# Group norm, neighbourhood-attention projections and first-head loads in one stage

**Profiler page.** One profiled execution on the slowest core, in us unless ns is written; L12 is line 12 of the kernel. 1 busy time (PEld: TensorE's weight loads), 2 busy tenths in 40 slices (PEclk: granted clock), 3 DMA queues, 4 the chain that ended last, 5 costly groups with the idle time before them and its releaser, 6 DMA issues. The chain is left out here.

```text
span 2446.7 us, 46128 instructions; the slowest of 8 cores (2437.0 to 2446.7 us)
## 1 busy us (share of the span) xinstructions
PE 2112.7 (86%) x15633; PEld 1316.6 (54%) x15633; DVE 1628.9 (67%) x4046; ACT 1373.5 (56%) x3073; POOL 1145.2 (47%) x1034
## 2 busy tenths in 40 slices
PE   4599999736999999999999999999486996899993
PEld 2477777434555555555555555555145554455542
DVE  4587788454777778787877778785234663677852
ACT  4288888412566666666666666666122552366661
POOL 2111211001799999889999999999202002000000
PEclk9799999756899999999999999999675996699995
DMA  4222222022111212031221212010303000121101
GB/s 154 66 44 42 50 48 48 3 49 61 22 39 53 52 40 66 13 80 26 60 50 40 65 40 59 20 53 17 98 6 68 1 1 15 22 28 29 27 21 26
DMA packets 100801, 104.20 MB, mean 43 GB/s; under 512 B 71140, under 2 KB 89286, under 8 KB 97302
## 3 DMA queue, kind: packets, MB, share of 16 engines
q1 hardware_dynamic: 100566, 101.24, 18.4%
HBM read 44.34 MB, written 26.63 MB: 29 GB/s over the span
## 5 line engine op out<-in xcount | busy, mean ns | idle before, releaser
L1561 DVE TENSOR_REDUCE a_part_max<-a_psM 128x1 f32<-128x448 f32 (+1 forms) x1600 | 982.8, 671 | 308.6 <-PE a_psM L1427 307.8
L1534 ACT ACTIVATE a_prob<-a_psS 128x448 f32<-128x448 f32 (+1 forms) x1800 | 821.8, 540 | 365.3 <-PE a_psS L1441 360.3
L1441 PE MATMUL a_psS<-a_QS,a_KS 97*128 97x448 f32 (+1 forms) x1800 | 675.7, 392 | 10.1 <-DMA a_QS<-a_neg 6.2
L1427 PE MATMUL a_psM<-a_KS,a_QS 96*128 96x448 f32 (+1 forms) x1792 | 661.6, 391 | 26.0 <-DVE a_part_max L1561 13.6
L1335 POOL TENSOR_TENSOR a_sums<-a_sums,a_prob 128x448 f32<-128x448 f32 x448 | 523.0, 1167 | 64.3
L1335 POOL TENSOR_TENSOR a_sums<-a_prob 128x448 f32<-128x448 f32 x448 | 510.8, 1161 | 33.3 <-ACT a_prob L1534 33.3
L1441 PEld LDWEIGHTS a_psS<-a_QS,a_KS 97*128 97x128 f32 x1800 | 339.1, 190 | 267.8 <-ACT a_prob L1534 142.9
L1427 PEld LDWEIGHTS a_psM<-a_KS,a_QS 96*128 96x128 f32 (+1 forms) x1792 | 336.0, 192 | 118.1 <-DVE a_part_max L1561 75.3
L1456 PE MATMUL a_psO<-a_prob,a_V 128*32 128x448 f32 (+1 forms) x3456 | 398.8, 544 | 0.0
L512 ACT ACTIVATE na_S<-na_S,na_low 112x280 f32<-112x280 f32 x448 | 223.4, 524 | 60.8 <-DVE na_low L544 58.3
L446 PE MATMUL na_psT<-ident,na_S 112*100 112x112 f32 (+1 forms) x1344 | 203.4, 264 | 17.2 <-ACT na_probT L500 12.8
(11 more groups left out here) (288 smaller groups left out, 1920.2 us busy)
## 6 DMA issues: line engine op xcount, KB each, us to landing
scratch_a_part<-a_O SPq DMA_DIRECT2D x56, 224.0 KB
a_sides<-scratch_a_part SPq DMA_DIRECT2D x8, 1568.0 KB, 7.6
scratch_na_qk<-np_parts SPq DMA_DIRECT2D x14, 448.0 KB, 2.6
na_QS<-scratch_na_qk SPq DMA_DIRECT2D x64, 98.0 KB
na_KS<-scratch_na_qk SPq DMA_DIRECT2D x64, 98.0 KB
a_KS<-a_k_hi SPq DMA_DIRECT2D x16, 392.0 KB
a_QS<-a_q_hi SPq DMA_DIRECT2D x16, 392.0 KB
scratch_a_den<-a_D SPq DMA_DIRECT2D x224, 1.8 KB
```

What stands on the lines that cost most here:

```text
L1427: mm = pe.matmul(psM[0:QC, bank + i, 0:KB], QS[u % qk.bufs][SPLIT_ROWS, QC * c:QC * (c + 1)], KS[u % qk.bufs][SPLIT_ROWS, KB * kb:KB * (kb ...
L1441: pe.matmul(psS[:, n % RING, 0:TB], KS[u % qk.bufs][r, P * c:P * (c + 1)], QS[u % qk.bufs][r, TB * s:TB * (s + 1)], start=True, stop=True) ...
L1534: act.activation(prob[:, n % PROBS, :], psS[:, n % RING, 0:TB], ACT.Exp, scale=scale).then_inc(exp_done, 1)
L1561: dve.tensor_reduce(part_max[0:QC, seg[0] % 2, at:at + len(pairs)], psM[0:QC, bank:bank + len(pairs), 0:KB], AX.X, ALU.max).then_inc(item_ ...
```

**Old kernel.**

| what | before |
|---|---|
| median of 3 runs | 2444.9 us (2444.01 to 2446.96) |
| profiled execution: its own time | 2448.47 us |
| profiled execution: span of the slowest core | 2446.7 us |
| spans of the 8 cores | 2437.0 to 2446.7 us |
| PE busy | 2112.7 us, 86% |
| DVE busy | 1628.9 us, 67% |
| ACT busy | 1373.5 us, 56% |
| POOL busy | 1145.2 us, 47% |

**Task.**

```python
x = x + _L0_conv_ref(_gn(x), ...)      # group norm, then 7x7 neighbourhood attention (the stages changed)
x = _L1_conv_ref(x, ...)
t = _to_tokens(x)
t = t + _L2_attn_ref(_ln_t(t), ...); t = t + _L2_ffn_ref(_ln_t(t), ...)
t = t + _L3_attn_ref(_ln_t(t), ...); t = t + _L3_ffn_ref(_ln_t(t), ...)

def _gn(v, G=32, eps=1e-05):           # v: (2, 64, 56, 56)
    g = v.reshape(B_, G, C_ // G, H_, W_)
    m = jnp.mean(g, axis=(2, 3, 4), keepdims=True)
    s = jnp.var(g, axis=(2, 3, 4), keepdims=True)
    return ((g - m) / jnp.sqrt(s + eps)).reshape(v.shape)

def _L0_conv_ref(x, w_qkv, b_qkv, rpb, w_proj, b_proj):   # K = 7, 8 heads of 8
    qkv = xh @ w_qkv.T + b_qkv
    q, k, v = qkv[0] * scale, qkv[1], qkv[2]
    attn = einsum(q, k of the 7x7 window) + bias
    a = softmax(attn); out = einsum(a, v of the window)
    return out @ w_proj.T + b_proj
```

**Change tried.** Three stages become one and a part of the next. There is no Taug: the products for q and k read T itself, 64 rows of one batch, in two products per job (q and k, 64 columns each), and the bias is added by ScalarE and VectorE in one instruction each, with the batches alternating between jobs. The scale of q is multiplied into the weights, and q's order by tiles comes from the product's access pattern. X comes in two DMAs; ScalarE squares X with the mean as its bias; the Sqrt table is loaded early. Values are interleaved with the jobs from the fifth on. POOL does every memset, the window copies and the first head's bias; seven stores can be on their way instead of four. The mask, the first bias lines and the first head's q and k are loaded inside this stage, whose end waits for both batches' loads.

```diff
--- before.py
+++ after.py
@@ -105,148 +105,187 @@
-def load_and_group_norm(nc, core, x_in, consts, gains):
+def normalise_and_project(nc, core, x_in, consts, gains, wqk, wv, qk, V_all, QS, KS, mask, mask_in, gathered, first_lines,
+                          first_bias, first_loads):
+    scale = -float(C // HEADS) ** -0.5
+    JB, JR, V_BANKS, PER = 4, 7, 4, TILES_X // 2
+    VW = HEADS * VN_NA
+    jobs = [(b, j) for j in range(NB) for b in range(B)]
+    fills = range(0, len(V_BLOCKS), PER)
+    EARLY = 4
+    WX = N // 2
+    def rows_in(n):
+        return min(VY, HH - V_BLOCKS[n][0])
     with ExitStack() as ctx:
+        stored = [sem(f"stored{i}") for i in range(JR)]
+        col, pairs = sb("col", [P, 8]), sb("pairs", [P, P])
+        wqks, qk_bias, wvs = sb("wqk", [P, P]), sb("qk_bias", [P, 1]), sb("wv", [P, B * VW])
+        bias = sb("bias", [KX * VY, PER * B * VW])
+        windows = sb("windows", [P, TILES_X, HH * KX])
+        parts = core.room[:, 0:JR * 2 * TB].bitcast(F32R).rearrange("p (i r n) -> p i r n", i=JR, r=2)
+        psJ = ctx.enter_context(nc.psum_tensor("np_psJ", [P, JB, 512], F32))
+        psV = ctx.enter_context(nc.psum_tensor("np_psV", [P, V_BANKS, 512], F32))
...
         @block.sync
         def _(sp):
...
+            x_rows = x_in.rearrange("b c h w -> (b c) (h w)")
+            for i in range(2):
+                sp.dma_start(X[:, WX * i:WX * (i + 1)], x_rows[:, WX * i:WX * (i + 1)]).then_inc(x_here[i], 16)
             sp.dma_start(pairs[:], consts["pair_mean"]).then_inc(pair_mean, 16)
             for b in range(B):
...
+                sp.dma_start(wqks[rows(b), :], wqk[0:C, :]).then_inc(w_here, 16)
+            sp.dma_start(qk_bias[:], bass.AP(wqk.tensor, C * P, [[1, P], [1, 1]])).then_inc(w_here, 16)
             sp.dma_start(bias[:], bass.AP(wv.tensor, C * VW, [[0, KX * VY], [0, PER * B], [1, VW]])).then_inc(bias_here, 16)
             sp.wait_ge(wv_cleared, 1)
             for b in range(B):
                 sp.dma_start(wvs[rows(b), VW * b:VW * (b + 1)], wv[0:C, :]).then_inc(wv_here, 16)
+            sp.dma_start(mask[:], mask_in).then_inc(first_here, 16)
+            sp.dma_start(gathered[:].rearrange("p y x -> p (y x)"), first_lines).then_inc(first_here, 16)
+            sp.dma_start(core.ident[:], consts["ident"]).then_inc(loaded, 16)
+            sp.dma_start(core.chan_mean[:], consts["chan_mean"]).then_inc(loaded, 16)
+            for b in range(B):
+                for k, gain in enumerate(gains):
+                    sp.dma_start(core.gains[rows(b), k:k + 1], gain).then_inc(loaded, 16)
             for n, (b, j) in enumerate(jobs):
                 sp.wait_ge(lo_done, n + 1)
                 sp.dma_start(qk[b, :, :, block_of(j)].rearrange("a r n -> r a n"),
                              parts[:, n % JR].bitcast(F32)).then_inc(stored[n % JR], 16)
             for i in range(JR):
                 sp.wait_ge(stored[i], 16 * len(jobs[i::JR]))
+            sp.wait_ge(qk_cleared, 2 * B)
+            for b in range(B):
+                for dst, lines in first_loads(b):
+                    sp.dma_start(dst, lines).then_inc(qk_loaded, 16)
+            sp.wait_ge(loaded, 16 * (2 + B * len(gains)))
+            sp.wait_ge(qk_loaded, 128 * B)
+        @block.gpsimd
+        def _(pool):
+            pool.memset(core.eps[:], 1e-5).then_inc(eps_set, 1)
+            pool.memset(wvs[:], 0.0).then_inc(wv_cleared, 1)
+            for x in (*QS, *KS):
+                pool.memset(x[:].bitcast(F32), 0.0).then_inc(qk_cleared, 1)
+            for n, (y, x) in enumerate(V_BLOCKS):
+                if y + VY > HH:
+                    pool.memset(V_all[:, B * VW * n:B * VW * (n + 1)], 0.0).then_inc(v_cleared, 1)
+            pool.memset(V_all[:, B * VW * len(V_BLOCKS):], 0.0).then_inc(v_cleared, 1)
+            pool.wait_ge(normed, 2)
+            for t, x in enumerate(FIRST_X):
+                pool.tensor_copy(windows[:, t, :].rearrange("p (y x) -> p y x", x=KX),
+                                 T[:].rearrange("p (y x) -> p y x", x=WW)[:, :, x:x + KX]).then_inc(windowed, 1)
+            pool.wait_ge(act_done, 1)
+            pool.wait_ge(first_here, 16 * 2)
+            for op in first_bias(pool):
+                op.then_inc(bias_made, 1)
+        @block.vector
+        def _(dve):
+            for i in range(2):
+                dve.wait_ge(x_here[i], 16)
+                dve.tensor_reduce(col[:, i:i + 1], X[:, WX * i:WX * (i + 1)], AX.X, ALU.add).then_inc(part_done, 1)
+            dve.wait_ge(pe_done, 1)
+            dve.tensor_scalar(col[:, 2:3], psV[:, 0, 0:1], -1.0, None, ALU.mult).then_inc(dve_done, 1)
+            dve.wait_ge(w_here, 16 * (B + 1))
+            dve.tensor_scalar(wqks[:, 0:C], wqks[:, 0:C], scale, None, ALU.mult).then_inc(scaled, 1)
+            dve.tensor_scalar(qk_bias[0:C, :], qk_bias[0:C, :], scale, None, ALU.mult).then_inc(scaled, 1)
+            dve.wait_ge(act_done, 2)
+            dve.reciprocal(col[:, 5:6], col[:, 4:5]).then_inc(dve_done, 1)
+            dve.wait_ge(dve_done, 2)
+            for i in range(2):
+                dve.tensor_scalar(T[:, WX * i:WX * (i + 1)], X[:, WX * i:WX * (i + 1)], col[:, 2:3], col[:, 5:6],
+                                  ALU.add, ALU.mult).then_inc(normed, 1)
+            def lower(n):
+                dve.wait_ge(hi_done, n + 1)
+                if n == 0:
+                    dve.wait_ge(scaled, 2)
+                dve.scalar_tensor_tensor(parts[:, n % JR, 1, :], psJ[:, n % JB, 0:TB], qk_bias[:], parts[:, n % JR, 0, :].bitcast(F32),
+                                         ALU.add, ALU.subtract).then_inc(lo_done, 1)
+            def take_values(k):
+                first = fills[k]
+                r = slice(0, KX * rows_in(first))
+                if k == 0:
+                    dve.wait_ge(v_cleared, TILES_X + 1)
+                    dve.wait_ge(bias_here, 16)
+                dve.wait_ge(v_ready, k + 1)
+                dve.tensor_tensor(V_all[r, B * VW * first:B * VW * (first + PER)], psV[r, k % V_BANKS, 0:B * VW * PER],
+                                  bias[r, :], ALU.add).then_inc(v_copied, 1)
+            for n in range(len(jobs)):
+                lower(n)
+                if n >= EARLY:
+                    take_values(n - EARLY)
+            for k in range(len(jobs) - EARLY, len(fills)):
+                take_values(k)
+        @block.scalar
+        def _(act):
+            act.wait_ge(eps_set, 1)
+            act.activation(col[:, 6:7], core.eps[:], ACT.Sqrt)
+            act.wait_ge(dve_done, 1)
+            act.activation(R[:], X[:], ACT.Square, bias=col[:, 2:3], accum_out=col[:, 3:4]).then_inc(act_done, 1)
+            act.wait_ge(pe_done, 2)
+            act.activation(col[:, 4:5], psV[:, 1, 0:1], ACT.Sqrt, bias=core.eps[:]).then_inc(act_done, 1)
+            act.wait_ge(scaled, 2)
+            for n in range(len(jobs)):
+                act.wait_ge(qk_ready, n + 1)
+                if n >= JR:
+                    act.wait_ge(stored[n % JR], 16 * (n // JR))
+                act.activation(parts[:, n % JR, 0, :], psJ[:, n % JB, 0:TB], ACT.Identity, bias=qk_bias[:]).then_inc(hi_done, 1)
         @block.tensor
         def _(pe):
-            pe.wait_ge(w_here, 16)
-            for n, (b, j) in enumerate(jobs):
...
+            pe.wait_ge(pair_mean, 16)
+            for i in range(2):
+                pe.wait_ge(part_done, i + 1)
+                mm = pe.matmul(psV[:, 0, 0:1], pairs[:], col[:, i:i + 1], start=(i == 0), stop=(i == 1))
+            mm.then_inc(pe_done, 1)
+            pe.wait_ge(act_done, 1)
+            pe.matmul(psV[:, 1, 0:1], pairs[:], col[:, 3:4], start=True, stop=True).then_inc(pe_done, 1)
+            def project(n):
+                b, j = jobs[n]
+                if n >= JB:
+                    pe.wait_ge(lo_done, n - JB + 1)
+                if block_of(j).stop > WX:
+                    pe.wait_ge(normed, 2)
+                here = T[rows(b), block_of(j)]
+                pe.matmul(psJ[0:C, n % JB, 0:TB], wqks[rows(b), 0:C], here.rearrange("p (y t x) -> p t y x", t=TILES_X, x=QX),
+                          start=True, stop=True)
+                pe.matmul(psJ[C:P, n % JB, 0:TB], wqks[rows(b), C:P], here, start=True, stop=True).then_inc(qk_ready, 1)
+            def make_values(k):
+                first = fills[k]
+                if k == 0:
+                    pe.wait_ge(wv_here, 16 * B)
+                    pe.wait_ge(windowed, TILES_X)
                 if k >= V_BANKS:
                     pe.wait_ge(v_copied, k - V_BANKS + 1)
@@ -256,42 +295,17 @@
                                    windows[:, FIRST_X.index(x), KX * y:KX * (y + rows_in(first))], wvs[:],
                                    start=True, stop=True)
                 mm.then_inc(v_ready, 1)
-
-        @block.scalar
...
+            pe.wait_ge(scaled, 1)
+            pe.wait_ge(normed, 1)
+            for n in range(len(jobs)):
+                project(n)
+                if n >= EARLY:
```

(114 more changed lines are left out.)

34 lines of the change are left out of this document (13 added, 21 removed).

**Outcome.** The edit saved 1.3% of the run time.

The changed kernel took 2420.77 us (median of 4, 2410.69 to 2466.47) against 2444.45 us before (median of 4), a ratio of 0.9866 with a 95% interval of 0.9833 to 0.9899: by the ratio 33 us less (25 to 41). One execution of the changed kernel (2466.47 us), and the profiled one of the kernel with the copies put back, ran at a lower granted clock on one die or both; the ratios and means here leave such out, and of the latter profile only the first 93 us are read.

What follows compares the result with a forecast made beforehand. A chain of stages, with no engine full, was taken to bound the kernel where the change acts. Scores starting near 75 us instead of 107.16 save 32 us: 2444.9 - 32 = 2413 us, range 2402 to 2425.

Steps and rivals of the forecast that it cites:

- The copy and one barrier are worth about 13 us.: Between norm and first product: removing the Taug copy and one barrier saves about 13 us.
- The norm gets about 6 us quicker, T's first half is there at 16.5 us.: Norm: one pass of 1.85 us, two table loads and a later reduction start go; T whole at 17.4 us.
- Putting the loads of mask, bias and first head under the values helps.: End of the merged stage: these loads run under the value fills, coming off the chain before the scores; no separate size.
- The loads take 20 us.: After the last job's store, near 51 us: 16 loads of 98 KB at 79 GB/s take 20 us, to about 71.
- Two 64-column products side by side keep a job near 1.5 us, 21 us in all.: q and k jobs on PE: two passes over 448 columns each, their products running beside each other.
- The last job ends at 48 us, the fills between 58 and 71, the scores begin near 75.: Merged stage: ten fills among the jobs, 34 fills costing 17 to 33 us; scores near 75 instead of 107.16 us.
- The rest of the kernel is unchanged.: Behind the scores' start: nothing changes, 2444.9 - 32 = 2413; slower only if attention runs at the lower clock, about 2460.
- The memsets.: Before the values: the change removes PE's stop from 61 to 68 us behind VectorE's clearing.

**Why the prediction came true, and where its steps missed.**

The forecast was 2413 us (2402 to 2425), 32 us less than before. Measured were 2420.77 us as a median, 24 us less, and 0.9866 (0.9833 to 0.9899) as a ratio, which is 33 us (25 to 41). The time fell because the neighbourhood attention begins earlier: its scores begin at 71.7 us instead of 105.0 in the mean over the cores, at 78.0 instead of 107.9 on the latest core.

**The main cause is that the products no longer wait for a copy of the normed tensor and a stage boundary.** In the kernel before TensorE stood from the end of the norm at 23.03 us until 35.93 for the copy, the barrier and the weights behind it. In the changed kernel the first product comes at 18.61 us, 0.2 us after the half of T that it reads. In the mean over the cores the first product comes 17.7 us earlier, the last fill (a PSUM tile of values) 26.7 us earlier, and the scores 33.3 us earlier. So more than half of the gain stands in front of the first product. Another 9.0 us are won between it and the last fill, and 6.6 between the last fill and the scores, as the loads are then already under way.

Runs with parts put back agree. With the norm in a stage of its own again, with its two DMA copies and the weights loaded after it, the kernel took 0.9959 of the time before: 23 of the 33 us were gone, and the scores began 24.4 us later than in the changed kernel. With the two copies alone put back, and the products waiting for them, it took 0.9918, 13 us more than the changed kernel, and the scores began 12.5 us later. The first product was nearly as late there (32.1 us in the mean) as with the whole boundary (33.0), in part because the copies, beside the early loads, landed only after 9.7 to 12.1 us instead of 7.6. The other 10 us came behind it: the values waited 3.8 to 9.8 us for weights ordered behind the boundary, and all cores ran slow products. With mask, bias and first-head loads all put back behind the stage the kernel took 0.9908, 10 us more. The two intervals overlap, so the time alone does not show a loss; the scores' begin, 9.5 us later in the mean, does.

Step by step:

- *The copy and one barrier are worth about 13 us.* That is what they took in the kernel before (12.9 us). Put back into the changed kernel, the boundary cost more, 23 us, since the values there wait for late weights too, which in the old order they did not.
- *The norm gets about 6 us quicker, T's first half is there at 16.5 us.* This term was too large. In the mean over the cores T was whole at 18.6 us instead of 22.7, 4.1 us earlier; on the slowest core its first half was there at 18.4. The second half of X arrived late (VectorE waited 0.94 us for it on that core), so that the group's mean was known only 0.5 us earlier than before.
- *Putting the loads of mask, bias and first head under the values helps.* Half of this step failed. With q and k alone loaded after the stage again the kernel took 0.9872, no different from 0.9866. They can't be loaded before the last job is stored, at 53 us on the slow cores. There are then only 10 us of values to hide some 20 us of loads, and in the merged stage all 16 must land where the old order waited for the first 8. The mask and bias lines, which depend on nothing, are the loads that pay: 6.4 of the 9.5 us in the begin of the scores.
- *The loads take 20 us.* They took 21, from their issue at 53.6 us to the last packets at about 75; they started later than the 51 us forecast. The core's 16 DMA engines were 43% busy from 54 to 78 us, at 67 GB/s. The Trainium skill, page "DMA: Bandwidth & Descriptors", section "Why a DMA increments its semaphore by 16 and not by 1", says that a DMA is spread over the largest number of engines up to 16 that divides the slowest dimension of both its sides, which for loads of 8 rows would be 8 engines. At most half of the 16 would then be busy, and the 43% agrees with that.
- *Two 64-column products side by side keep a job near 1.5 us, 21 us in all.* They do start together (18.61 and 18.61 us). But a job between two fills took 1.7 us at the low clock and under 1 us at the high one, and of the first four jobs two ran at a time, one of each batch, about 0.8 us a job at the low clock. The misses pull in opposite directions.
- *The last job ends at 48 us, the fills between 58 and 71, the scores begin near 75.* 49.4, 64 and 78.0 us on the slowest core. (With a fill at 0.49 us the sum gives 60, not 58.) The jobs were summed at the low clock, and on five cores this was so. On three it was not: their last job starts at 36 to 37 us, and they begin the scores at 62 to 70. That the slowest core came so near the sum is partly luck, as the first product was 2 us late, and the mis-sized jobs evened out to 1.4 us.
- *The rest of the kernel is unchanged.* In the mean over the cores it nearly is: the stage of the scores takes 341.2 us instead of 338.4, and what follows it is 3.7 us shorter. On core 7 that stage takes 341.6 us instead of 337.1, so 4.5 of its 29.3 us were given back. The trace has one stop of TensorE of 2.2 to 3.3 us in it (2.8 us near 183 us on core 2, put down to issue); the longest of this kind in the profile before is 1.2 us. Its cause wasn't tried.
- *The memsets.* Clearing KS took VectorE 5.3 us in front of the values, during which TensorE stopped for 7 us before. In the new order the values end 11 us before the last load lands, so I read this part as worth little; it was not run alone.

Why the cores differ was a question of the clock. In the changed kernel TensorE waits for POOL's windows after the fifth job. On three cores the products had become quick before, the wait took 0.62 to 0.85 us, and they stay quick (granted clock 1.00, the 2.4 GHz level; 0.54 us a product). On three the products had become quick too, the wait took 1.13 to 1.22 us, and by 26 us they are slow again (granted clock 0.50, the 1.2 GHz level; 0.95 us a product). On two they had not become quick yet. (For these two the profile lists a granted clock of 1.00 although a product takes 0.95 us, so the length of the product decides.) The five stay at the slow products until the values stand alone.

With values interleaved only from the ninth job on no fill waited for the windows, and all eight had their last job at 31 to 34 us, in part because eight jobs then ran two at a time and fewer fills lay between the rest. Three cores still dipped, two of them without a stop. With nine products of ones put on TensorE during the norm but the wait left in place only two cores began the jobs quickly. The wait then took 1.0 to 2.0 us, all eight had slow products again behind it, and their last job started at 46 to 49 us. So the wait is the likely cause, though these runs changed more than the wait alone. The Trainium skill, page "TensorE: Matmul & The Clock Gate", section "What's actually happening", puts it as "the default state is throttled, and activity releases the throttle"; the products that become quick during the first jobs and slow again behind the wait agree with it. The five slow cores do not: TensorE was busy there for some 25 us (14.00 of 14 us from 36 to 50 us on core 7) and the clock stayed at the lower level, and here the measurement decides. The metric is the slowest core, so three quick cores of eight brought it nothing.

**What to carry to other kernels.**

When stages are merged, price each dependence that the boundary imposed by itself, and price it in the new order too. Here copy and boundary took 13 us before, and cost 23 us when they were put back, while the loads put back behind the stage cost about 10. Start early what depends on nothing (mask, bias lines, weights); moving a load that depends on the stage's last store gained nothing measurable where the stage then waited for all of it. Products on different halves of the rows can run side by side, but only while nothing that uses all rows stands between them. After interleaving, look for the first short wait of TensorE and at all cores' product times, not at one core's: here waits of 0.6 to 0.9 us went with cores that stayed quick, and waits of 1.1 to 1.2 us with cores that fell back and ran their last job 10 us later.

**What the runs showed of the hardware that I had not expected.**

- Nine products of 448 columns on TensorE during the norm gave the jobs a quick start on only two of eight cores (0.56 us a product, 0.79 to 0.98 on the others). On all eight what speed was reached was lost behind a wait of 1.0 to 2.0 us: no gain, ratio 0.9889.
- The records show a granted clock of 1.00 up to its first change: cores 2 and 6 read 1.00 from 24 to 36 us with products of 0.95 us, as the kernel before did from 36 to 57 us with products of 0.95 us that start 0.75 us apart. Durations tell the level there, not the column.
- Once low, the clock stayed low for 25 us with TensorE busy all the time (on core 7 14.00 of 14 us at 0.50 from 36 to 50 us), on the mixture of 64-row jobs and fills; it rose after the fills stood alone. Once high, the same mixture held it on three cores of the changed kernel (13 us at 0.54 us a product). With values from the ninth job on, core 1 dropped in the middle of it, to 0.63 us at 24 us and to 0.95 us at 31, the latter 2 us after a stop of 0.83 us.
- The copies of T, 784 KB each, cost more beside the early loads than alone: they landed 9.7 to 12.1 us after their issue there, against 7.6 before the change and with the norm in a stage of its own.
